# Graph attention over 8192 nodes: a tile of every 64th row in place of 128 rows in a row

## The diff under test

The rows of a tile are now t, t + 64, t + 128, ... in place of 128 t to 128 t + 127. Partition p holds rows 64 p to 64 p + 63 over all tiles, which lie next to one another in `x`, in the output and in the table. The numbers of nodes, by which the table is gathered, stay as they are. The path for tiles that the lists can't hold, which isn't taken with this input, reads the table in blocks of 128 rows in a row as before.

```diff
-    x_rows = x.rearrange("(t p) d -> p t d", p=P)
-    adj_rows = adj.rearrange("(t p) j -> p t j", p=P)
-    out_rows = out.rearrange("(t p) d -> p t d", p=P)
-    table_rows = table[0:N, :].rearrange("(t p) c -> p t c", p=P)
+    x_rows = x.rearrange("(p t) d -> p t d", p=P)
+    adj_rows = adj.rearrange("(p t) j -> p t j", p=P)
+    out_rows = out.rearrange("(p t) d -> p t d", p=P)
+    table_rows = table[0:N, :].rearrange("(p t) c -> p t c", p=P)
+    table_blocks = table[0:N, :].rearrange("(b p) c -> p b c", p=P)
@@
-                            sp.dma_start(table_block[:].unsqueeze(1), table_rows[:, one(j), :]) \
+                            sp.dma_start(table_block[:].unsqueeze(1), table_blocks[:, one(j), :]) \
```

## The computation

```python
h = jnp.maximum(_layernorm(x, axis=-1), 0.0)
wh = jnp.matmul(h, weight).reshape(n, H, OUT_PER_HEAD)
logit_parent = jnp.einsum('nhf,hf->nh', wh, a_src)
logit_child = jnp.einsum('nhf,hf->nh', wh, a_dst)
e = jax.nn.leaky_relu(logit_parent[:, None, :] + logit_child[None, :, :], ALPHA)
att = jnp.where(adj[..., None] > 0, e, NEG_BIG)
att = jax.nn.softmax(att, axis=1)
h_prime = jnp.einsum('njh,jhf->nhf', att, wh)
x = x + h_prime.reshape(n, -1)
```

## The kernel as it stood

| | |
|---|---|
| median of 3 runs | 814.8 us (814.61 to 815.87) |
| the profiled execution's own time | 815.65 us |
| its span | 813.8 us |
| busy in the span | TensorE 605.3, VectorE 663.4, ScalarE 559.2, GpSimd 445.4 us |
| moved by DMA | 299.09 MB in 69043 packets, 368 GB/s over the span |
| packets under 2 KB | 29477 |
| TensorE's granted clock | 0.807 of full speed |

### Profiler output for the unedited kernel

The page is one execution under the profiler, slowest core; times in us unless marked ns, Lnnn a source line. Parts: engine busy times, 40 slices in busy tenths (PEclk is TensorE's granted clock), DMA queues, the critical chain, the costliest instruction groups (busy, mean ns, idle before and its releaser), DMA issues.

```text
span 813.8 us, 13003 instructions
## 1 busy us (share of the span) xinstructions
PE 605.3 (74%) x2710; PEld 380.4 (47%) x2757; DVE 663.4 (82%) x2670; ACT 559.2 (69%) x679; POOL 445.4 (55%) x397
## 2 busy tenths in 40 slices
PE   0685777787778877788778877787777877778755
PEld 0662344454445454455444445445454544445444
DVE  8735888888888888888888888888888888888874
ACT  1899886767767677676777768667776777766500
POOL 3002665656556566566655666556665666655660
PEclk9898788877888778887787877878788787887875
DMA  9999999999999999999999999999999999999110
GB/s 261 407 323 348 417 413 415 411 416 414 415 409 404 408 409 400 389 415 390 411 391 393 411 388 412 387 400 402 392 410 388 413 389 390 411 387 378 34 36 12
DMA packets 69043, 299.09 MB, mean 368 GB/s; under 512 B 11940, under 2 KB 29477, under 8 KB 36259
## 3 DMA queue, kind: packets, MB, share of 16 engines
q1 hardware_dynamic: 47522, 277.17, 85.5%
q0 software_dynamic: 12288, 17.55, 6.2%
q10 hardware_dynamic: 9216, 4.20, 1.8%
HBM read 298.78 MB, written 8.52 MB: 378 GB/s over the span
## 4 chain that ended last, share of the span: by engine, by line
PE 44%; DVE 21%; ACT 20%; issue 11%; DVEq 1%; ACTq 1%; POOL 1%; POOLq 0%
PE summed L1230 16%; PE words L1193 15%; DVE edge L732 9%; ACT edge L523 8%; ACT edge L529 7%; PE words L1182 5%; PE summed L1231 3%; DVE work L920 2%; PE small L1215 2%; ACT expd L596 2%; DVE exp_sum L890 1%; PE small L1202 1%; DVE work L832 1%; DVE share_more L904 1%; DVE share_edge L910 1%
## 5 line engine op out<-in xcount | busy, mean ns | idle before, releaser
L475 POOL DMA_INDIRECT near_all<-table,index x320 | 359.7, 1124 | 161.0 <-issue 161.0
L523 ACT ACTIVATE edge<-adj_ring 128x2048 bf16<-128x2048 f32 x128 | 243.5, 1903 | 40.6 <-ACT out_stage L601 40.1
L1193 PE MATMUL words<-edge,eye_bits 128*128 128x512 bf16 x978 | 262.1, 404 | 9.6 <-ACT edge L529 5.4
L529 ACT ACTIVATE edge<-edge 128x2048 bf16<-128x2048 bf16 x128 | 244.4, 1910 | 4.0
L1230 PE MATMUL summed<-work,eye 128*128 128x128 f32 x640 | 150.8, 418 | 90.0 <-DVE work L920 90.0
L481 POOL DMA_INDIRECT near_all<-table,index x64 | 78.9, 1233 | 186.4 <-issue 142.6
L1230 PEld LDWEIGHTS summed<-work,eye 128*128 128x128 f32 x640 | 132.1, 309 | 102.3 <-DVE work L920 102.2
L1193 PEld LDWEIGHTS words<-edge,eye_bits 128*128 128x128 bf16 x1024 | 102.1, 114 | 139.3 <-issue 40.6
L732 DVE TENSOR_SCALAR edge<-adj_ring 128x2048 bf16<-128x2048 f32 x128 | 156.5, 1223 | 0.0
L583 ACT ACTIVATE found<-small 128x1 f32<-128x1 f32 x64 | 10.9, 171 | 155.1 <-PE small L1202 155.1
L767 DVE MAX8 found<-words 128x8 int32<-128x256 f32 x256 | 91.1, 419 | 3.5 <-PE words L1193 3.5
(11 more groups left out here) (103 smaller groups left out, 789.9 us busy)
## 6 DMA issues: line engine op xcount, KB each, us to landing
adj_ring<-in_adj_dram SPq DMA_DIRECT2D x256, 1024.0 KB, 9.2
near_all<-table,index POOLq DMA_INDIRECT x384, 5.7
table<-near_all SPq DMA_DIRECT2D x4, 1056.0 KB, 11.1
out_dram<-out_stage ACTq DMA_DIRECT2D x64, 64.0 KB, 7.2
att_all<-in_L_gnn_att_weight_dram SPq DMA_DIRECT2D x1, 128.0 KB, 3.6
w_aug<-in_L_gnn_weight_dram SPq DMA_DIRECT2D x1, 64.0 KB, 1.8
x_all<-in_x_dram SPq DMA_DIRECT2D x4, 0.5 KB, 9.6
table<-mean_stage SPq DMA_DIRECT2D x1, 0.5 KB
```

What stands on the lines that cost most here:

```text
L475: pool.indirect_dma_start(near[k][:, s, :], None, table, bass.IndirectOffsetOnAxis(ap=index[k][:, s:s + 1].bitcast(U32), axis=0), bounds_c ...
L523: nc.scalar.activation(edge[b][:, q * CHUNK:(q + 1) * CHUNK], adj_ring[:, b * CHUNKS + q, :], ACT.Sign) \
L529: nc.scalar.activation(edge[b][:, q * CHUNK:(q + 1) * CHUNK], edge[b][:, q * CHUNK:(q + 1) * CHUNK], ACT.Relu).then_inc(edges_by_scalar, 1)
L1193: done = nc.tensor.matmul(words[b][:, h * BANK:(h + 1) * BANK], eye_bits[:, c, :], edge[b][:, at:at + BANK], start=False, stop=(c == BITS ...
```

## On the chip

Slower: a run takes 31.2% more time than it did.

| | before | every 64th row |
|---|---|---|
| median | 815.3 us (814.6 to 817.5, 4 runs) | 1092.0 us (1066.6 to 1112.8, 4 runs) |
| span of the profiled execution | 813.8 us | 1064.8 us |
| DMA packets | 69043 | 59826 |
| DMA rate over the span | 368 GB/s | 281 GB/s |

The change makes the kernel 31% slower: the ratio is 1.3117, 95% interval 1.3082 to 1.3152. Two of the four executions of the change took 1066.6 and 1073.9 us, the other two 1110.0 and 1112.8; the ratio and the profile are of the faster pair.

What follows compares the result with a forecast made beforehand. Engines were taken to set the loop's pace, memory 8% behind. At 363 GB/s a tile takes 12.5 us; 62 tiles times 1.25 us add 78 us, making 893, stated as 900 us, range 811 to 985.

Steps and rivals of the forecast that it cites:

- What bounds the loop: In the loop, engines set the pace at 11.28 us a tile; its 4.55 MB take 10.4 us at 437 GB/s, margin 8%.
- the waits of adj's loads for freed buffers: In the loop, loads of adj wait 414.9 us in all for freed buffers; no engine waits for them.
- That the steps of 2 MB might meet: In loads of adj, 128 equal, aligned 2 MB steps may meet in the same memory parts; slower had chance 0.69.
- the rate at 2 MB: Loop rate taken as 363 GB/s, middle of 437 and 290: 12.5 us a tile, 78 us more.
- The ratio taken from the Trainium skill: Loop rate by the skill's copies, 207 GB/s at 512 KB pitch, 164 at 2 MB: 346 GB/s, about 930 us.
- That the longer runs would bring little: Before the loop, 8 KB runs of x and the table remove only costs off the path: 0 to 2 us gained.

## Afterwards

### Why the prediction was right in its direction and short by more than half

- **The main cause.** Reading 128 rows of adj exactly 2 MB apart lowered the rate of all transfers in the loop to 288 to 307 GB/s, from the 398 to 408 at which the engines had taken data before, and the engines then waited for the loads of adj. That alone is the whole loss. With only the rows of adj changed the kernel took 1094.9 us; with only them put back, everything else changed, 815.9 us, a ratio of 0.9995 (0.9985 to 1.0006) to the kernel before. Nor is it the distance, since rows 63 apart in place of 64 took 814.6 us, and rows 4 KB less than 2 MB apart 816.7 us. The exact step of 2 MB makes the loss of 31%; steps of 512 KB cost nothing (815.7 us) and of 1 MB 0.9% (823.8 against 816.0 us). Each of these kernels but the one with adj put back was run once; the kernel before lay between 814.6 and 817.5 us in every run, the changed one between 1066.6 and 1112.8.
- **What bounds the loop: right.** The prediction took the engines as the limit with a margin of 8% left to the memory: 4.55 MB for each tile of 11.28 us, against a highest seen rate of 437 GB/s. At 512 KB and at 2 MB less 32 KB the margin held and no time was lost. At 2 MB it was used up: ScalarE, which had waited for no load, waited 386.7 us for loads, and VectorE 224.3 us. One reading beside it was short. The prediction put the waits of adj's loads for freed buffers at 414.9 us in all; those are the waits for VectorE's conversions alone, and ScalarE's add 138.3 us, so it is 553.2 us. It changes nothing in the sum.

```profile
SPq L390 <- ACT edge L523: 138.3, 64, 3.9
```

- **That the steps of 2 MB might meet: right, in direction.** It stood at a chance of 0.69, with no row of the trace before behind it. The Trainium skill, "DMA: Bandwidth & Descriptors", section "Latency and other measured facts", has copies from device memory to device memory slower at a row pitch of 2 MB than at 512 KB, and a pitch of 4 MB back at the full rate once it is padded by 4 KB. The runs agree that 2 MB is slow, and at 2 MB a step shorter by 4 KB also undoes the loss: 816.7 us in place of 1094.9.
- **The step that failed: the rate at 2 MB.** The prediction took 363 GB/s, the middle of two bounds, of which the lower was the rate of another thing, x's 512-byte packets at 290. It made 12.5 us a tile and 78 us of loss. Measured were 297 GB/s, the mean of three stretches of the loop (288, 295 and 307). With the bytes of a tile over this rate it is 4.55 MB / 297 GB/s = 15.3 us a tile, 4.0 us more than before; times 62, about 250 us, where the profiled spans differ by 251.0 us. The form of the sum was right and one term was mis-sized. The range was as wrong as its middle: its end of 985 us stands for about 325 GB/s, though the prediction's own lower bound of 290 GB/s led to about 1090 us. That this bound lies so near to the measured rate is chance, since it was the rate of small packets and the slow loads are of 8 KB. A middle of two bounds that bear on different things is no estimate, and a range must reach both of them.
- **The ratio taken from the Trainium skill was too mild here.** By the 164 against 207 GB/s that the Trainium skill, "DMA: Bandwidth & Descriptors", section "Latency and other measured facts", has for such copies, the estimate was 346 GB/s and about 930 us. This loop, whose loads bring runs of 8 KB into the core's own memory, kept 297 of 437 GB/s, the best of any slice of 1.5 us in the kernel before; that is a ratio of 0.68 in place of 0.79. The measurement decides.
- **That the longer runs would bring little: right.** With the rows of adj put back, x came in at over 400 in place of 290 GB/s, and pieces of the table landed in 5.4 in place of 11.1 us, but nothing had been waiting for either. A piece of x had taken 3.6 us to come in, and VectorE 5.99 us before it turned to the next one. The expected gain of 0 to 2 us was measured as 0.4 us, with an interval from 1.2 us of gain to 0.5 us of loss, so it can't be told from none. VectorE's statistics of x even began 0.33 us later.
- **How a lost rate becomes lost time.** A rate lost is hidden only up to the margin. The kernel with rows 1 MB apart shows the edge: for 120 us its rate fell from 403 to about 377 GB/s, loads landed after 15.2 in place of 9.2 us in the median of the whole kernel, and the ring of eight chunks hid most of that delay. Once nearly all of the ring is on its way, the engines take the pace of the loads. In the changed kernel landing took 28.3 us and a chunk came each 3.82 us, so about 7.4 of the eight were on their way; adj alone came in at 274 GB/s.
- **What stays open.** Which part of the memory the rows meet in wasn't tried. That streams which walk in step through equal low addresses collide fits the six kernels of the experiments, but no run shows the collision itself. With 512 KB and 1 MB the range of addresses shrank too, to 64 and 128 MB, so where the loss begins is known only for the two together. The rate alternates between about 400 and about 250 GB/s, and the turns repeat with every eight loads: in both kernels with steps of 2 MB the third to sixth load of a cycle took 479 to 525 ns a packet, the first 319 to 323. Whether that is the place in the ring or the place within 64 KB of addresses wasn't tried. The Trainium skill, "DMA: Bandwidth & Descriptors", section "Latency and other measured facts", names channel aliasing of lock-stepped streams as an inference. No run here shows it.

### What to carry to other kernels

Before rows are dealt out in another order, look at the step between the runs that one transfer reads at once: an exact 2 MB brought this loop from 403 down to 297 GB/s, while 4 KB less cost nothing. Longer runs pay only where something waits for that transfer; here the packets of 512 bytes had been off the path. A kernel whose engines set the pace can still be within 8% of the memory, so take the bytes of a tile over its time before calling a transfer hidden, and let the range of a forecast reach the price of the slowest rate that you can't rule out.

### What the runs showed of the hardware

- Runs of 8 KB from 128 rows exactly 2 MB apart: a median packet of 309 ns as ever, but 34% above 400 ns (1.9% before), and 297 GB/s in the loop. At 2 MB less 4 KB: 2.2% above 400 ns. Most of the slow packets belong to the same five of every eight loads.
- The onset is steep: no loss at 512 KB, 0.9% of the time at 1 MB, 31% at 2 MB (one execution each for the first two, whose range of addresses was narrower too).
- The busy share of the DMA engines told nothing of the loss: 0.99 to 1.01 in the loop at 288 GB/s and at 408 GB/s alike. The rate and the time to landing told.
- TensorE's granted clock was lower where it had less to do: 0.70 to 0.74 of full speed in the slowed loop against 0.80 before. TensorE wasn't on the path there: it has 4% of the chain that ended last, against 44% before, and its packing matmuls took 412 ns in place of 404.
- The scattered stores of the output, 128 rows of 512 bytes now 32 KB apart, cost nothing that the comparison with the rows of adj put back could show.
